# TensorE transposes in place of DMA transposes in a linear-attention and FFN kernel

## The diff under test

All tiles are turned by eight TensorE transposes into PSUM, and ScalarE copies the result out (`cache`, as the first 16 tiles had it, and the new `xn2t`). The turned tiles lie in free halves of `PS_A`, `PS_H` and `PS_G`, so attention, the FFN, the denominators and the weight pieces get waits for the copies. The last two tiles, which shared a slot's order, are taken one behind the other; the last tile is centred by VectorE with a mean from GpSimd instead of being shifted by GpSimd, and is finished and stored in two halves.

```diff
-    def ps_den(b): return (PS_A if b == 0 else PS_H)[0:16, 512:1024]
+    def ps_den(b): return PS_A[0:16, 512:1024] if b == 0 else PS_H[0:16, 0:512]
+    def ps_turn(g):
+        if g < NT:  return ps_t[g % 2]
+        if g < B0:  return ps_t[0]
+        return ps_th[1 if g in (B0, B0 + 6) else 0]
+    def ps_turn2(g):
+        if g < NT:  return ps_th[1]
+        return ps_tg if ps_att(g) is PS_G else ps_t[0]
...
         # SyncE: turn_a(g), turn2(g) (dma_start_transpose) removed
+            def store_last():
+                g = NG - 1
+                e.wait_ge(v_yh, 1)
+                e.dma_start(out=y_d[rows(g), 0:512], in_=x1_b[g % 5][:, 0:512])
+                e.wait_ge(v_y, g + 1)
+                e.dma_start(out=y_d[rows(g), 512:1024], in_=x1_b[g % 5][:, 512:1024])
...
         # TensorE
             def t1(g):
+                if g >= NT:
+                    e.wait_ge(a_xt, g)
...
+                elif g >= B0:
+                    if s < 3:
+                        e.wait_ge(v_p, 2 * NCH)
+                    else:
+                        e.wait_ge(a_t, s - 2)
...
+            def t2(g):
+                e.wait_ge(g_xn2, g + 1)
+                if g in (0, 7):
+                    e.wait_ge(a_xt, B0 + g if g else B0 + 1)
+                if g < 2:
+                    e.wait_ge(v_p, 2 * NCH)
+                elif g < NT:
+                    e.wait_ge(a_t, g - 1)
+                for c in range(NCH):
+                    i = e.transpose(chunk(ps_turn2(g), c), chunk(xn2_b[g % 2], c), eye_b[:])
+                i.then_inc(p_t2, 1)
...
             def attend(g):
+                if g > NT + 1:
+                    e.wait_ge(a_t2, g - 1)
...
-            def ffn_half(g, h, b):
+            def ffn_half(g, h, b, u):
                 if h == 0:
-                    e.wait_ge(s_t2[g % 2], 16 * (g // 2 + 1))
+                    e.wait_ge(a_t2, g + 1)
+                    if u is not None and u != B0 + 6:
+                        e.wait_ge(a_xt, u + 1)
+                    if b is not None:
+                        e.wait_ge(a_den, b + 1)
...
-                elif b is not None:
-                    e.wait_ge(a_den, b + 1)
+                elif g + 1 < NT:
+                    e.wait_ge(a_t2, g + 2)
...
+                if T >= B0 and k_tile(T) is not None:
+                    t1(k_tile(T))            # behind attend and den
                 if steps:
                     q_step(steps[0])
+                if b_tile(T - 1) is not None and s - 1 < NT:
+                    t2(s - 1)                # ahead of the FFN's first half
...
+                if b_tile(T - 1) is not None and s - 1 >= NT:
+                    t2(s - 1)                # between the FFN's halves
...
+                for g in b_tiles(T)[1:]:
+                    attend(g)                # the last tile, behind the FFN
...
         # ScalarE
+            def xn2t(g):
+                e.wait_ge(p_t2, g + 1)
+                if g >= 2:
+                    e.wait_ge(p_h, g - 1)
+                e.activation(xn2t_b[g % 2][:], ps_turn2(g), AF.Copy).then_inc(a_t2, 1)
...
         # VectorE, the last tile
+            def finish_last():
+                g = NG - 1
+                spare = (g + 1) % 5
+                e.tensor_scalar(x1_b[spare], t_b[g % 2], mb4_s[g % 2][:], 1.0, ALU.add, ALU.mult)
...
+                for h in range(2):
+                    hs = slice(h * 512, (h + 1) * 512)
+                    i = e.scalar_tensor_tensor(x1_b[g % 5][:, hs], x1_b[spare][:, hs], r4_s[g % 2][:],
+                                               x1_b[g % 5][:, hs], ALU.mult, ALU.add)
```

More of the change, by code:

```diff
@@ L163, in build_nc @@
     ps_t = [PS_A[:, i * 512:(i + 1) * 512].bitcast(BF16) for i in range(2)]
-    ps_gt = [ps_t[0], PS_G[:, 0:512].bitcast(BF16)]
+    ps_th = [PS_H[:, i * 512:(i + 1) * 512].bitcast(BF16) for i in range(2)]
+    ps_tg = PS_G[:, 0:512].bitcast(BF16)
+    ps_gt = [ps_t[0], ps_tg]
     ps_kv = [PS_A, PS_G]
@@ L175, in ps_den @@
     def ps_den(b):
-        return (PS_A if b == 0 else PS_H)[0:16, 512:1024]
+        return PS_A[0:16, 512:1024] if b == 0 else PS_H[0:16, 0:512]
+    def ps_turn(g):
+        if g < NT:
+            return ps_t[g % 2]
+        if g < B0:
+            return ps_t[0]
+        return ps_th[1 if g in (B0, B0 + 6) else 0]
+    def ps_turn2(g):
+        if g < NT:
+            return ps_th[1]
+        return ps_tg if ps_att(g) is PS_G else ps_t[0]
     xnt3 = xnt.rearrange("p (c n) -> p c n", c=NCH)
@@ L193, in build_nc @@
         s_w = {n: sem(f"loaded_{n}") for n in ("eye", "wq", "wv", "a1", "a2")}
-        s_ta = [sem(f"xn_transposed{i}") for i in range(2)]
-        s_t2 = [sem(f"xn2_transposed{i}") for i in range(2)]
+        s_last = sem("last_half_stored")
         s_den = sem("den_spread")
@@ L206, in build_nc @@
         g_x1 = sem("pool_x1_shifted")
+        g_m4 = sem("pool_last_mean")
         v_const = sem("dve_const")
@@ L215, in build_nc @@
         v_kv = sem("dve_kv_half")
+        a_t2 = sem("act_xn2t")
         v_qf = sem("dve_qf")
@@ L219, in build_nc @@
         v_x1 = sem("dve_x1")
+        v_c4 = sem("dve_last_centred")
+        v_yh = sem("dve_last_half")
         v_y = sem("dve_y")
@@ L235, in build_nc @@
         p_t1 = sem("pe_t1")
+        p_t2 = sem("pe_t2")
         p_k = sem("pe_k")
@@ L290, in load_b @@
                 e.dma_start(out=xb_b[n % 3][:], in_=x_d[rows(g), :]).then_inc(s_xb[n % 3], 16)
[L292 to L306, removed]
             def spread(b):
@@ L332, in store @@
                 e.dma_start(out=y_d[rows(g), :], in_=x1_b[g % 5]).then_inc(s_out[g % 5], 16)
+            def store_last():
+                g = NG - 1
+                e.wait_ge(v_yh, 1)
+                e.dma_start(out=y_d[rows(g), 0:512], in_=x1_b[g % 5][:, 0:512]).then_inc(s_last, 16)
+                e.wait_ge(v_y, g + 1)
+                e.dma_start(out=y_d[rows(g), 512:1024], in_=x1_b[g % 5][:, 512:1024]
+                            ).then_inc(s_out[g % 5], 16)
             load_first()
@@ L341, in _ @@
                     keep(b)
[L342 to L346, removed]
                 if 3 <= T + 3 < NSTAGE:
@@ L361, in _ @@
                     load_b(s + 3)
-                if b_tile(T - 3) is not None:
+                if s - 3 == NG - 1:
+                    store_last()
+                elif b_tile(T - 3) is not None:
                     store(s - 3)
+            e.wait_ge(s_last, 16)
             for i in range(5):
@@ L433, in shift4, with mean4 @@
                                 ALU.add, ALU.mult).then_inc(g_x1, 1)
+            def mean4():
+                g = NG - 1
+                e.wait_ge(a_t, g + 1)
+                e.tensor_scalar(mb4_s[g % 2][:], ss_s[g % 2][:, 2:3], -1.0 / D, 0.0,
+                                ALU.mult, ALU.add).then_inc(g_m4, 1)
             def rstd2(g):
@@ L452, in norm3 @@
                 if g >= 2:
-                    e.wait_ge(s_t2[j], 16 * (g // 2))
+                    e.wait_ge(p_t2, g - 1)
                 e.tensor_scalar(xn2_b[j], x1_b[g % 5], r3_s[j][:], mb3_s[j][:],
@@ L470, in _ @@
                     centre(T)
+                if s - 3 == NG - 1:
+                    mean4()
+                for g in b_tiles(T - 1)[1:]:
+                    norm3(g)
                 if b_tile(T - 3) is not None:
                     rstd4(s - 3)
-                for g in b_tiles(T):
+                for g in b_tiles(T)[:1]:
                     rstd2(g)
-                if b_tile(T - 3) is not None:
+                if b_tile(T - 3) is not None and s - 3 < NG - 1:
                     shift4(s - 3)
@@ L478, in _ @@
                     norm1(k_tile(T + 1))
-                for g in b_tiles(T):
+                for g in b_tiles(T)[:1]:
                     norm3(g)
+                for g in b_tiles(T)[1:]:
+                    rstd2(g)
         @block.tensor
@@ L489, in t1 @@
             def t1(g):
+                s = g - B0 if g < B0 + 4 else g + 2 - B0
                 e.wait_ge(g_xn, g + 1)
-                if g >= 2:
+                if g >= NT:
+                    e.wait_ge(a_xt, g)
+                elif g >= 2:
                     e.wait_ge(a_xt, g - 1)
+                if g == 18:
+                    e.wait_ge(a_gt, 1)
+                elif g == 19:
+                    e.wait_ge(a_kvt, 1)
+                elif 19 < g < B0:
+                    e.wait_ge(a_kv, 2 * (g - 19))
+                elif g >= B0:
[3 more added lines that the diff above has]
+                        e.wait_ge(a_t, s - 2)
+                    if s == 1:
+                        e.wait_ge(a_den, 2)
+                    elif g == B0 + 6:
+                        e.wait_ge(a_t2, s - 1)
                 for c in range(NCH):
-                    i = e.transpose(chunk(ps_t[g % 2], c), chunk(xn_b[g % 3], c), eye_b[:])
+                    i = e.transpose(chunk(ps_turn(g), c), chunk(xn_b[g % 3], c), eye_b[:])
                 i.then_inc(p_t1, 1)
+            def t2(g):
```

(69 more changed lines are left out.)

## The computation

```python
phi = lambda x: jax.nn.elu(x) + 1.0          # x: 16 x 2048 x 1024, 16 heads of 64
def attn(x):                                  # linear attention
    q, k, v = x @ Wq, x @ Wk, x @ Wv          # per head, 64 x 64
    qf, kf = phi(q), phi(k)
    kv = einsum('bhsd,bhse->bhde', kf, v)
    z = sum(kf, axis=2)
    ctx = (qf @ kv) / (qf . z + 1e-6)
    return combine(ctx) @ Wo
def ffn(x):
    return tanh(x @ weight @ aux_weight1 @ aux_weight2 + bias)
x = x + layernorm(attn(layernorm(x)))
x = x + layernorm(ffn(layernorm(x)))
```

## The kernel as it stood

| | before |
|---|---|
| median time of 3 runs | 498.6 us |
| profiled execution | 500.39 us |
| span of its slowest core (core 1) | 498.7 us |
| spans of the eight cores | 488.3 to 498.7 us |
| busy: TensorE, ScalarE, GpSimd, VectorE | 393.2, 318.9, 306.0, 272.8 us |
| DMA packets, of which under 512 B | 80418, 55152 |
| DMA transposes of `xn2t_b`, time to landing: least, median, most | 3.0, 3.4, 13.4 us |

### Its profile

How to read it: one execution, slowest core, us unless ns; L and a number is a source line. 1 busy time by engine, 2 the same in 40 slices (tenths; PEclk the granted TensorE clock), 3 DMA queues, 4 the chain that set the end, 5 groups by cost and what they waited for, 6 DMA issues and landing times.

```text
span 498.7 us, 9296 instructions; the slowest of 8 cores (488.3 to 498.7 us)
## 1 busy us (share of the span) xinstructions
PE 393.2 (79%) x2624; PEld 189.0 (38%) x2624; DVE 272.8 (55%) x325; ACT 318.9 (64%) x462; POOL 306.0 (61%) x490
## 2 busy tenths in 40 slices
PE   0444699997788869598679788997989998989961
PEld 0333455544343434243234344442433443434420
DVE  2354478989599753447265464764463645262412
ACT  1476767995666455377557587885787785655742
POOL 4577776883245265438767656575666676667673
PEclk9999999999998999799879899998999999989987
DMA  7999996656594569922875594784495684875243
GB/s 176 268 238 269 246 261 215 178 143 146 165 149 118 118 181 188 237 66 67 222 163 122 157 250 130 165 208 135 119 218 172 167 220 131 200 224 183 71 126 126
DMA packets 80418, 86.52 MB, mean 173 GB/s; under 512 B 55152, under 2 KB 63472, under 8 KB 80368
## 3 DMA queue, kind: packets, MB, share of 16 engines
q1 hardware_dynamic: 73392, 64.44, 51.0%
q10 hardware_dynamic: 4608, 16.78, 10.9%
q0 software_dynamic: 2368, 4.72, 6.5%
HBM read 60.88 MB, written 16.91 MB: 156 GB/s over the span
## 4 chain that ended last, share of the span: by engine, by line
PE 23%; issue 20%; POOL 20%; DMA 15%; DVE 11%; ACT 6%; SPq 2%; POOLq 1%; ACTq 1%; DVEq 0%
PE PS_H L485 11%; POOL r_s L390 7%; POOL ve_s L388 6%; PE PS_A L485 5%; DVE big_aq L774 5%; DMA xn2t_b<-big_aq 5%; DMA first<-x 4%; PE PS_K L485 3%; PE PS_G L485 3%; DMA xb_b<-wk 2%; POOL mb_s L449 2%; POOL first L402 2%; DVE kf_b L713 2%; ACT junk_b L938 1%; DMA xnt<-first 1%
## 5 line engine op out<-in xcount | busy, mean ns | idle before, releaser
L485 PE MATMUL PS_H<-big_wt,xn2t_b 128*128 128x512 bf16 x432 | 104.9, 398 | 17.3 <-DMA xn2t_b<-big_aq 15.8
L390 POOL TENSOR_TENSOR r_s<-ve_s,pw_s 128x1 f32<-128x1 f32 x128 | 84.4, 660 | 19.6 <-POOL ve_s L388 0.9
L938 ACT ACTIVATE junk_b<-big_aq,nm_s 128x1024 bf16<-128x1024 f32 x32 | 36.8, 1148 | 69.5 <-DVE big_aq L774 69.4
L388 POOL TENSOR_SCALAR ve_s<-ss_s 128x1 f32<-128x1 f32 x96 | 30.2, 314 | 73.2 <-ACT junk_b L938 35.0
L485 PEld LDWEIGHTS PS_H<-big_wt,xn2t_b 128*128 128x128 bf16 x432 | 43.5, 102 | 75.0 <-issue 30.1
L774 DVE SCALAR_TENSOR_TENSOR big_aq<-PS_A,r_s,xb_b 128x1024 f32<-128x1024 f32 x24 | 30.6, 1275 | 74.5 <-POOL r_s L390 74.5
L485 PE MATMUL PS_A<-big_a,qf_b 128*128 128x512 bf16 x256 | 62.9, 403 | 7.9 <-DVE big_aq L774 7.8
L713 DVE SCALAR_TENSOR_TENSOR kf_b<-ex_b,kf_b 128x1024 bf16<-128x1024 bf16 x32 | 43.8, 1369 | 24.2 <-ACT ex_b L870 24.1
L781 DVE SCALAR_TENSOR_TENSOR big_aq<-big_aq,r_s 128x1024 f32<-128x1024 f32 x32 | 40.9, 1278 | 20.8 <-POOL big_aq L432 20.8
L721 DVE SCALAR_TENSOR_TENSOR qf_b<-exq_b,qf_b 128x1024 bf16<-128x1024 bf16 x32 | 46.6, 1458 | 3.4 <-ACT exq_b L880 3.4
L869 ACT ACTIVATE kf_b<-PS_K 128x1024 bf16<-128x1024 f32 x32 | 32.6, 1018 | 20.7 <-PE PS_K L485 16.6
(11 more groups left out here) (95 smaller groups left out, 687.1 us busy)
## 6 DMA issues: line engine op xcount, KB each, us to landing
first<-x ACTq DMA_DIRECT2D x32, 512.0 KB, 6.2
xb_b<-x SPq DMA_DIRECT2D x32, 512.0 KB, 5.0
y<-big_aq SPq DMA_DIRECT2D x32, 512.0 KB, 3.2
rdbc_b<-rden_scratch SPq DMA_DIRECT2D x16, 512.0 KB, 7.5
xb_b<-wt SPq DMA_DIRECT2D x8, 512.0 KB, 13.2
xb_b<-wo SPq DMA_DIRECT2D x8, 512.0 KB, 9.0
big_a<-a POOLq DMA_DIRECT2D x1, 2048.0 KB, 45.1
big_aq<-a POOLq DMA_DIRECT2D x1, 2048.0 KB, 78.2
```

The lines of the kernel that those rows point to most:

```text
L388: small(e.tensor_scalar(ve, var, scale, float(EPS_LN), ALU.mult, ALU.add))
L390: return e.tensor_tensor(dst, ve, pw_s[:], ALU.pow)
L485: return e.matmul(out, lhsT, rhs, start=start, stop=stop, skip_group_check=True)
L938: e.activation(junk(), x1_b[g % 5], AF.Square, bias=nm1_s[:, g:g + 1], accum_out=ss_s[j][:, 1:2]).then_inc(a_s3, 1)
```

## A guess before measuring

TensorE was taken as bound by late DMA transposes up to about 285 us and nearly full from about 350 us. The terms 26.7 + 6 + 2 - 16, about 19 us net, gave 480 us, leaned to 478 us, range 465 to 491.

## Measured

Change in run time: +2.8%.

The change made the kernel slower: 513.25 us (513.03 to 513.45) against 498.09 us (497.27 to 503.2), ratio 1.0282 with a 95% interval of 1.0213 to 1.0352. The forecast was 478 us, between 465 and 491. The kernel before now has a fourth run, so its median is 498.09 and no longer 498.6. Some executions of any of these kernels run in a slower state, in which cores show a lower granted clock; all times and ratios from here on leave those out.

What follows compares the result with a forecast made beforehand.

Steps and rivals of the forecast that it cites:

- The 28.7 us of waits for DMA transposes go: TensorE's waits for late DMA transposes over the whole run vanish, 28.7 us less about 2 us in the tail.
- About 6 us for bursts at full clock: Matmul bursts on TensorE that ran at a low clock after waits run at full clock, gaining 6 us.
- 26 tiles before 285 us cost about 12 us: Before 285 us, where TensorE paces the work, turning 26 tiles there costs about 12 us.
- 3 to 5 us in the full stretch behind it: In the later stretch where TensorE is nearly full, the added work costs 3 to 5 us.
- About 2 us from the split last store and the dropped shift: The split last store and the shift dropped from GpSimd give about 2 us.
- The way to the other side: Transpose, copy, matmul chains show about 1 us in each of 32 stages; time near 500 us; slower by over 2%: 0.07.

## Looking back

### Why the prediction was wrong

**The main cause.** The kernel after is slow because eight ScalarE copies stand at the wrong place in an engine that works in order. From slot 24 on, attention (part B) runs beside the last eight tiles of part A. ScalarE's copy of such a late part-A tile waits for a transpose that TensorE issues behind attention, and both squares that GpSimd and then VectorE's residual need stand behind that copy. With only these eight copies moved to VectorE the kernel took 499.53 us instead of 513.25, ratio to the kernel before 0.9981 (0.9947 to 1.0015), with all transposes, PSUM places and waits for the copies kept. The two times come from different sessions, each beside its own runs of the kernel before (501.2 and 498.09 us).

The slots say the same. The residual is made once per slot. Between residuals 0 and 10, the first and the eleventh, the seven slots that turn a late part-A tile (the eighth lies ahead of residual 0) took, on the median core, 77.2 us before, 88.5 after and 75.8 with the copies moved; the three slots that turn none took 31.5, 31.1 and 32.0. The residual waited for GpSimd for 18.1, 43.5 and 17.1 us there on core 0. That it is the order, and not ScalarE's load, rests on the kernel before with 48 added ScalarE copies that wait for nothing: 503.53 against 500.28 us. The copy is also 0.33 us shorter on VectorE (0.69 against 1.02), which for the seven copies is 2.3 of the 11.8 us that the stretch gained; a run with the copies on ScalarE, but behind the squares, would tell the two apart and was not made. The Trainium skill, "PSUM — Partial Sum Buffer", section "Engine vs sequencer instructions", says that the queue of ScalarE is strictly first in, first out; the trace agrees, with ScalarE idle 1.96 us at such a copy while the attention square behind it was held.

The change also puts VectorE's statistics of the next tile ahead of the key features from slot 24 on, which the diff above leaves out. That stayed in the run with the copies moved, so it is not what cost the time.

**"The 28.7 us of waits for DMA transposes go" failed.** The prediction summed TensorE's waits for late DMA transposes on the slowest core, took TensorE for what paces the kernel up to 285 us, and booked nearly all of the sum as gain. The waits went, but a wait on TensorE is a gain only where TensorE sets the slot. All recorded waits of TensorE were 85.7 to 94.4 us on the eight cores before and 85.0 to 91.8 us after. Between residuals 0 and 10 the slot was mostly set by the ring from ScalarE's squares over GpSimd to the residual: with no DMA wait left and the ring short again (the eight copies on VectorE), the stretch takes 107.9 us on the median core, and before the change, with 5.8 to 14.3 us of these waits in it, it took 109.0. What the waits did cost fell mostly on one core: core 1 had the 14.3 us there (the others 10.4 at most) and took 116.2 us for the stretch, and its span of 498.7 us set the time. The forecast took the slowest core's waits as a cost of the kernel; the median core stood at 489.8 us.

**"About 6 us for bursts at full clock" failed.** The prediction expected matmuls that had followed a long wait, at a low clock, to run at full clock. The mean granted clock between residuals 0 and 10 was 0.93 on the median core before and after: new waits took the place of the old ones. After a 2.30 us wait for the copied denominators, eight FFN matmuls took 3.27 us at a granted clock of 0.56, where eight at 1.00 took 1.89. With the eight copies on VectorE the clock of that stretch was 0.97.

**"26 tiles before 285 us cost about 12 us" had about the size and the wrong reason.** It meant TensorE's time for the added transposes. The stretch lost 10.7 us, but not to that: 46 groups of eight transposes put into the kernel before, waiting for nothing, cost 0.74% (0.39 to 1.08), about 3.7 us in the whole run, and 48 free ScalarE copies cost 0.63% (0.22 to 1.05), about 3 us. Together that is under half of the measured loss. With the turns of part B's 32 tiles given back to DMA the kernel still took 512.17 us. That the size came near is luck.

**"3 to 5 us in the full stretch behind it" held.** From residual 10 to 30 the median core lost 1.1 + 2.0 = 3.1 us.

**"About 2 us from the split last store and the dropped shift" failed.** From residual 30 to the end it is 29.7 us before and 31.5 after. The last residual came 7.1 us behind the one before it, instead of 1.2, since the two last tiles are taken one behind the other; from there to the end it was 24.4 instead of 28.4 us. The gain at the end was spent ahead of it.

**The way to the other side was named and priced too low.** The prediction had a chain of transpose, copy behind other ScalarE work, then matmul, of which about 1 us might show in each of 32 stages. That is a loss of some 12 to 13 us, about 511 us, but it took some 11 us off as hidden, without a row that shows it, and gave "near 500 us" a chance of 0.07. That was near the mechanism; the order it missed is that the copy also holds what stands behind it on ScalarE. Nor is the cost spread over 32 stages: the seven slots with a late part-A tile lost 11.3 us, 1.6 us each on average.

### What to carry to other kernels

Before a wait is booked as a gain, find the ring that sets the slot, and compare the slot on a core with few such waits and on one with many: where the quiet core is no faster per slot after the waits are gone, its waits were hidden. When a copy goes to an engine that works in order, look at what stands behind it there and at when its input arrives: a copy whose input comes late belongs behind the work that others wait for, or on another engine. Doing the added work without its waits, and moving only the copy, tells the two costs apart in a few runs.

### What the runs showed of the hardware

The copy of a turned tile out of PSUM (128 x 1024, bf16) took 0.69 us on VectorE and 1.02 us on ScalarE. The Trainium skill, "VectorE: DVE Perf Modes", section "The TRN2 errata", gives (120 + elements / mode factor) cycles at 0.96 GHz for VectorE and (172 + elements / mode factor) at 1.2 GHz for ScalarE, from PSUM; by that page an estimate, with a mode factor of 2 on VectorE and 1 on ScalarE, is 0.66 and 1.00 us, and both traces agree within 5%.

The time looked steadier without the DMA transposes: ten runs with the eight copies on VectorE spread over 2.6 us (498.65 to 501.29), and 13 runs of the kernel before in the same session over 6.6 us (496.21 to 502.78). But two kernels that keep them spread over 6.4 us (ten runs, with the free copies) and 3.1 us (nine runs, with the free transposes), so it is not shown that they make the spread.
